# Which of two waits stands ahead of the layer-norm statistics on VectorE

## What was changed

The wait of VectorE on `xr_d` (GpSimd is through with `xmv` of the group before) moves from `x_means`, ahead of the four `bn_aggr`, to `x_variances`, ahead of the `bn_stats`. There it takes the place of a wait on `xmv_d`, the count of VectorE's own earlier `bn_aggr`. The first of four `bn_stats` of a group, and whatever VectorE does behind it, now starts after GpSimd's `x_rstd` of the group before.

```diff
@@ x_variances(g, parity, tiles)
                     wait(dve, x_in[parity], 16 * (g // 2 + parity))
                 else:
                     wait(dve, x_in[parity], 8 * (g - parity) + 16 * parity)
-                wait(dve, xmv_d, 4 * g)
+                wait(dve, xr_d, 4 * g)
                 for t in tiles:
                     if first and g == 0 and t == 2:
                         dve.wait_ge(x_first[1], 16)
@@ x_means(g)
-                wait(dve, xr_d, 4 * g)
                 for t in range(T):
                     wait_apart(dve, xstat_d, 4 * g + t + 1)
                     nc.vector.bn_aggr(xmv[:, t, :], xstat[:, t, :]).then_inc(xmv_d, 1)
```

## The computation

```python
xn = _ln(x, ln_w, ln_b)
q = softmax((xn @ Wq + bq).reshape(b, t, h, dh), axis=-1)
k = softmax((xn @ Wk + bk + (1.0 - src_mask) * -1e6).reshape(b, t, h, dh), axis=1)
v = ((xn @ Wv + bv) * src_mask).reshape(b, t, h, dh)
att = einsum('bnhd,bnhl->bhdl', k, v)
y = einsum('bnhd,bhdl->bnhl', q, att).reshape(b, t, d)
scale, shift = split((silu(emb) @ W_emb + b_emb)[:, None, :], 2, axis=2)
hh = _ln(y, ln2_w, ln2_b) * (1.0 + scale) + shift
return x + silu(hh) @ W_out + b_out
```

## Where the time went without the edit

| | |
|---|---|
| profiled execution: time, span | 303.42 us, 301.6 us |
| PE busy | 291.4 us (97%) |
| DVE (VectorE) busy | 267.6 us (89%) |
| ACT (ScalarE) busy | 237.3 us (79%) |
| POOL (GpSimd) busy | 244.9 us (81%) |
| PE busy in the stretch 92 to 232 us | 140.00 of 140.00 us |
| DVE busy in the same stretch | 132.83 us |
| PE's waits from 60 to 240 us | none listed |
| share of PE in the chain that ended last | 89% |
| rows from DRAM: issue to landing, median | 4.2 us |
| `bn_stats` of group 5 (turn 2) | start at 48.95 us |

### Its profile

How to read it: one execution, slowest core, us unless ns; L and a number is a source line. 1 busy time by engine, 2 the same in 40 slices (tenths; PEclk the granted TensorE clock), 3 DMA queues, 4 the chain that set the end, 5 groups by cost and what they waited for, 6 DMA issues and landing times.

```text
span 301.6 us, 14383 instructions
## 1 busy us (share of the span) xinstructions
PE 291.4 (97%) x5530; PEld 248.3 (82%) x5530; DVE 267.6 (89%) x637; ACT 237.3 (79%) x592; POOL 244.9 (81%) x248
## 2 busy tenths in 40 slices
PE   7989999999999999999999999999999999999985
PEld 6578887888888888889888888989898898978764
DVE  5899899899999999999999999999999797967873
ACT  1567699697989798888979798888889798886543
POOL 3275689898999989898999989898999979783460
PEclk9999999999999999999999999999999999999999
DMA  6981551608254360908163361808061332002024
GB/s 203 291 289 57 166 175 43 210 5 248 72 159 157 94 219 28 286 1 255 59 189 124 105 209 39 275 1 296 18 189 54 116 128 69 3 4 73 4 72 139
DMA packets 28445, 38.61 MB, mean 128 GB/s; under 512 B 2433, under 2 KB 20481, under 8 KB 28418
## 3 DMA queue, kind: packets, MB, share of 16 engines
q1 hardware_dynamic: 28000, 37.94, 38.9%
q10 hardware_dynamic: 418, 0.30, 0.3%
HBM read 29.80 MB, written 8.45 MB: 127 GB/s over the span
## 4 chain that ended last, share of the span: by engine, by line
PE 89%; DVE 4%; POOL 2%; issue 2%; DMA 1%; ACT 1%; DVEq 0%; POOLq 0%
PE bk L1157 30%; PE bv L1157 29%; PE by L1157 16%; PE by L1242 5%; PE by L1219 5%; PE bv L1231 4%; DMA small<-in_columns_in 1%; DVE xstat L818 1%; POOL xr L488 1%; DVE w_qv_lo L894 0%; ACT k_t L643 0%; PE by L1383 0%; POOL xhat L497 0%; POOL xr L459 0%; POOL k_t L428 0%
## 5 line engine op out<-in xcount | busy, mean ns | idle before, releaser
L661 ACT ACTIVATE k_t<-k_t,kmax 128x64 f32<-128x64 f32 x240 | 60.5, 337 | 5.2 <-DVE kmax L953 5.0
L479 POOL TENSOR_TENSOR x_all<-x_all,bo_all 128x1024 f32 (+1 forms) x16 | 40.1, 2509 | 0.2
L448 POOL TENSOR_TENSOR xt_raw<-xt_raw,rows 128x512 f32<-128x512 f32 x28 | 36.3, 1298 | 4.4 <-DMA rows<-rows_dram 4.4
L450 POOL TENSOR_TENSOR xt_raw<-xt_raw,rows 128x512 f32<-128x512 f32 x28 | 36.1, 1290 | 2.2
L289 POOL TENSOR_TENSOR z_s<-z_s,mod_shift 128x512 f32<-128x512 f32 x30 | 30.7, 1046 | 6.2 <-DVE z_s L967 6.0
L439 POOL TENSOR_TENSOR h_lo<-h_s,h_hi 128x512 fp32r<-128x512 f32 x28 | 35.4, 1286 | 0.3 <-ACT h_hi L680 0.2
L615 ACT ACTIVATE y_s<-y_s,yr 128x256 f32<-128x256 f32 x56 | 29.1, 592 | 5.4 <-POOL yr L471 5.4
L1157 PE MATMUL bv<-w_o_hi,h_hi 128*128 128x256 f32 x112 | 29.4, 284 | 0.0
L1157 PE MATMUL bv<-w_o_lo,h_hi 128*128 128x256 f32 x112 | 28.9, 280 | 0.0
L600 ACT ACTIVATE v_s<-bk,small 128x256 f32<-128x256 f32 x32 | 15.2, 475 | 17.3 <-PE bk L1157 16.0
L1157 PEld LDWEIGHTS by<-kv,q_t 32*64 32x64 f32 x2048 | 22.3, 130 | 7.1 <-issue 6.4
(11 more groups left out here) (171 smaller groups left out, 863.4 us busy)
## 6 DMA issues: line engine op xcount, KB each, us to landing
x_all<-in_x SPq DMA_DIRECT2D x15, 512.0 KB, 6.6
out<-x_all SPq DMA_DIRECT2D x15, 512.0 KB, 4.9
xt_raw<-in_x_t SPq DMA_DIRECT2D x14, 512.0 KB, 6.0
rows<-rows_dram SPq DMA_DIRECT2D x14, 512.0 KB, 4.2
off<-in_mask_rows SPq DMA_DIRECT2D x16, 256.0 KB, 6.0
rows_dram<-xr_rows SPq DMA_DIRECT2D x56, 1.0 KB
x_all<-in_x SPq DMA_DIRECT2D x2, 256.0 KB, 3.4
z_s<-in_w_emb SPq DMA_DIRECT2D x1, 512.0 KB, 6.2
```

The lines of the kernel that those rows point to most:

```text
L448: nc.gpsimd.tensor_tensor(xc, xc, rows[:, parity, 0, :], ALU.mult).then_inc(xm_d, 1)
L450: nc.gpsimd.tensor_tensor(xc, xc, rows[:, parity, 1, :], ALU.add).then_inc(xs_d, 1)
L479: nc.gpsimd.tensor_tensor(xg, xg, bo_all[:, :].unsqueeze(1).broadcast_to([P, T, D]), ALU.add).then_inc(xb_d, 1)
L661: last = nc.scalar.activation(kk, kk, ACT.Exp, scale=-1.0, bias=kmax[:, c, n:n + 1])
```

## On the chip

New time over old: 1.0063, so slower.

The change is slower: 306.31 us, the median of 13 executions (304.46 to 309.35), beside 303.24 us (302.31 to 305.05) for the kernel before. The ratio is 1.0063, with a 95% interval of 1.0041 to 1.0086, or 1.9 us on 303.24. The ratio leaves out the most disturbed executions and so is not the quotient of the two medians.

A forecast was written before the change was run, and what follows sets the result against it. TensorE was taken to set the pace, waiting for nothing from 60 us on. The 303.24 us before plus 0.8 to 1.2 us of first-turn delay, less what smaller gaps hide, gave likeliest 304.3 us, range 303.5 to 304.9 us.

The forecast's parts named there:

- Steady turns free: In steady turns GpSimd ends group 4's statistics 6.2 us before group 5's bn_stats, so the moved wait costs nothing.
- VectorE loses 1.2 us, TensorE 0.8 us of it: First turn, bn_stats of group 3: VectorE stands 1.2 us; 0.4 us absorbed before the product with q, TensorE stands about 0.8.
- The delay then grows to nearly 1.2 us through the rows of group 2: Rows reach GpSimd 1.2 us later, delaying normalised y and its transposes; without slack TensorE's delay nears the full 1.2 us.
- Nothing behind has slack to give back: After the first turns' delay, nothing later in the kernel was expected to recover any of the 0.8 to 1.2 us.
- The number: Whole kernel: likeliest 304.3 us, range 303.5 to 304.9 us; chances faster 0.04, same 0.19, slower 0.77.
- 303.24 + 0.8 to 1.2: Whole kernel: time before plus TensorE's first-turn delay of 0.8 to 1.2 us, less what smaller gaps hide.

The follow-up runs named there:

- the change, second time: The unaltered change run once more against the kernel before on the same chip, reading each execution's granted clock: ratio 1.0050 (1.0019 to 1.0080), median 305.51 us.

## Review

### Why the prediction was right in its mechanism and wrong in its number

**The main cause.** Ahead of the statistics of the fourth group (group 3), in the first turn, VectorE stands 1.12 us until GpSimd is through with the group before. The masked keys, ScalarE's exponentials and its copies of q come 1.2 us later, and TensorE waits 0.87 us for q and starts that product 0.94 us later. (All such delays are counted from TensorE's transposes ahead of turn 1, as the two profiled executions differ by 0.52 us in start-up.) This delay is still there at the end, and where TensorE's clock was full in both kernels it is worth 1.20 us of time (305.14 and 303.94 us). With the wait put back for that group alone and left in its new place for all others, the ratio to the kernel before is 1.0002 (0.9974 to 1.0030). With the wait moved for that group alone it is 1.0057 (1.0026 to 1.0087). With no wait moved but 1.3 us of work added on VectorE at that place it is 1.0064 (1.0037 to 1.0091).

**Steady turns free: right.** The forecast had 6.2 us between the end of GpSimd's statistics and the next `bn_stats`. After the change they are 44.28 and 50.50 us, again 6.2 us, with no wait, and the kernel with only these groups changed is level with before.

**VectorE loses 1.2 us, TensorE 0.8 us of it: right.** Measured 1.21 and 0.94 us. The forecast took all 0.42 us between the end of the copies of q and the product as slack; after the change 0.14 us are left between them (32.58 and 32.72 us), so about 0.3 us were.

**The delay then grows to nearly 1.2 us through the rows of group 2: half right.** The rows are a path of their own, but they add nothing on top of q. They reach GpSimd 1.04 us later and not 1.2 us, as the way from their transposing to GpSimd's scaling takes 6.39 us (28.09 to 34.48 us) and took 6.57 us before (26.35 to 32.92 us). The transposes of y come 1.03 us later in the pair of traces. By the means of four traces of kernels in which VectorE does not stand there and five with the wait of group 3 moved, the delay is 0.94 us at the product with q, 0.88 us at the transposes of y and 0.97 us at the attention products behind them, so it does not grow. With those rows made ahead of the statistics it fell to 0.57 us at the attention products, and at full clock (TensorE's mean granted clock at 0.997 or more) the kernel lay 0.64 us over before, where the wait moved for group 3 alone cost 0.95 us. So the rows keep the delay from shrinking.

**Nothing behind has slack to give back: held, as far as the traces can tell.** In the two profiled executions the delay reads 0.98 us at the product with q of turn 13 (253.97 and 252.47 us) and 0.80 us at the last one (282.46 and 281.14 us). But TensorE has small gaps, with no release that the profile shows, that differ from one execution to the next. By them alone the last product starts 258.17 to 259.30 us after the transposes ahead of turn 1 in the four traces in which VectorE does not stand. Their mean is 258.77 us and that of the five traces with the wait of group 3 moved is 259.85 us, 1.08 us later.

**The number: wrong.** The forecast was 304.3 us, with 303.5 to 304.9 us as range; the median was 306.31 us and the ratio gives 1.9 us over before, where the sum had about 1.1 us. The step that failed is the sum, "303.24 + 0.8 to 1.2": its delay is the right size, 1.20 us at full clock where the change and the kernel before ran side by side (305.14 and 303.94 us). What it had no term for is TensorE's clock behind the longest wait of the last turns. In some executions it falls to 0.50 there, and their mean granted clock is 0.994 or less. These take 1.7 us more in the kernel before (305.60 and 303.94 us) and 2.1 us more in the change (307.24 and 305.14 us). Of the 13 timed executions of the change 7 were of this kind, so the median 306.31 us is one of them. The other 6 lie between 304.46 and 305.62 us, and their median, 304.76 us, is inside the range. That more than half of the 13 had the lowered clock may be chance: over all executions of the change it was 19 of 48. The base of the sum was low as well. Its three executions lay within 0.3 us of each other and gave no hint of the spread, and in three later sets the kernel before had medians of 304.00 to 304.44 us.

**That the wait has a part in the clock's fall is shown** on the kernel before: with one more product of 0.86 us in that wait, none of 12 executions had a lowered clock, beside 13 of 29 without it, and with five none of 12 beside 7 of 17. It is not shown on the change, where 3 of 12 had one with the product and 6 of 12 without. **That the change makes the fall more frequent is not shown** either: 19 of 48 executions of the change had a lowered clock, beside 30 of 81 of the kernel before. So the part of the 1.9 us beyond 1.2 us stays open. The clock's spread is the likeliest source but this is argued only: it is larger than that part, the 95% interval reaches down to 1.2 us (1.0041 x 303.24 is 304.48), and the executions with a lowered clock lie 1.64 us apart (307.24 and 305.60 us, 6 and 13 of them), so that the fall may cost more after the change.

With five products in that wait, more than it holds, the change lay 2.5 us over the kernel before (308.22 and 305.72 us, 6 and 12 executions with no overlap), and this is not explained in full. The two profiled executions differ by 3.0 us in span. Of this 0.94 us is the delay of the first turn, and the rest is nearly all in TensorE's gaps without a release: 1.14 beside 0.60 us in turn 2, and 2.14 beside 0.70 us in the last turns. Whether the change makes these gaps longer stays open; over all eleven traces the gaps of the last turns add up to 0.70 to 2.29 us, in kernels of both kinds.

### What to carry to other kernels

A wait that was free ahead of a consumer may not be free ahead of the producer: moving it up takes away the overlap of the work between, and one looks for a place, here in the first turn, where the released side ends after that work begins. Where TensorE has no waits for the rest of the kernel, a stand in the first turn is paid to the end, and its size is read at TensorE, after subtracting what the engines between absorb. A difference of a few tenths of a per cent should be read among executions of equal granted clock, and the spread of three executions is no measure of a kernel's spread.

### What the runs showed of the hardware

- TensorE's granted clock fell to 0.50 behind a wait of 1.97 us in one execution, and stayed at 1.00 behind a wait of 2.03 us in another (the change, second time). The wait alone does not decide it.
- The kernel before with one useless product in that wait was faster than without: 0.9972 (0.9951 to 0.9992). At full clock the two are alike (303.76 and 303.94 us), and with the product no execution had a lowered clock.
- A product of 512 columns of plain float32 (identity and x) took two records of 0.43 us each, where products of 512 columns with split operands (a high and a low part, in fp32r) follow each other every 0.23 us (23.52 and 23.75 us in the trace of before).
- The first x landed 0.52 us later in one profiled execution than in the other, with the same transfers ahead of it. A comparison of two traces has to be anchored behind such a shift.
